# Graph attention layers: node maxima by a reversed scan instead of gathers, destination terms scattered before the tiles, one gather of 25 columns behind them

**Profiler page.** The page is one execution under the profiler, slowest core; times in us unless marked ns, Lnnn a source line. Parts: engine busy times, 40 slices in busy tenths (PEclk is TensorE's granted clock), DMA queues, the critical chain, the costliest instruction groups (busy, mean ns, idle before and its releaser), DMA issues.

```text
span 5328.9 us, 95246 instructions
## 1 busy us (share of the span) xinstructions
PE 3521.8 (66%) x22609; PEld 2666.3 (50%) x22610; DVE 3030.7 (57%) x7006; ACT 963.9 (18%) x1878; POOL 2831.8 (53%) x2908
## 2 busy tenths in 40 slices
PE   0666699999799999999665500666655530366655
PEld 0555445555577777776455500555555530355544
DVE  4999601111588888887559814444447972444434
ACT  0344400010244444443112100000002110000001
POOL 2000142000477777775137777777735777777770
PEclk9899899999899999999776655666666665556566
DMA  2200011000222222221225534566734552566661
GB/s 57 27 0 0 12 53 52 1 1 13 86 74 75 74 76 76 75 77 48 78 52 109 115 99 133 154 189 193 195 94 84 107 124 86 171 165 189 194 177 48
DMA packets 562065, 484.59 MB, mean 91 GB/s; under 512 B 192481, under 2 KB 468841, under 8 KB 559260
## 3 DMA queue, kind: packets, MB, share of 16 engines
q0 software_dynamic: 86864, 172.48, 13.6%
q1 hardware_dynamic: 395884, 172.96, 12.3%
q10 hardware_dynamic: 79200, 137.73, 8.4%
HBM read 337.28 MB, written 145.62 MB: 91 GB/s over the span
## 4 chain that ended last, share of the span: by engine, by line
PE 37%; POOL 31%; issue 15%; DVE 7%; DMA 3%; SPq 2%; ACT 1%; DVEq 1%; POOLq 0%; ACTq 0%; PEldq 0%
POOL mem L592 28%; PE ps L825 9%; PE ps L989 6%; PE ps L815 3%; PE ps L972 3%; PE ps L1025 3%; PE ps L1014 3%; POOL gat L592 2%; PE ps L711 2%; DVE rings L1512 1%; PE ps L740 1%; PE ps L746 1%; SPq L485 1%; PE ps L1007 1%; PE ps L734 1%
## 5 line engine op out<-in xcount | busy, mean ns | idle before, releaser
L592 POOL DMA_INDIRECT mem<-tab,srcI x1616 | 1641.7, 1016 | 690.6 <-issue 487.1
L785 PE MATMUL ps<-rings 128*128 128x128 f32 x3328 | 778.0, 406 | 450.1 <-DVE rings L1599 381.6
L592 POOL DMA_INDIRECT rings<-tab,srcI x832 | 848.4, 1020 | 303.7 <-issue 248.7
L785 PEld LDWEIGHTS ps<-rings 128*128 128x128 f32 x3328 | 668.6, 298 | 559.5 <-issue 559.2
L1584 DVE TENSOR_TENSOR rings<-iota,dloc 128x512 f32<-128x512 f32 x624 | 428.4, 687 | 656.4 <-PE ps L785 648.1
L825 PE MATMUL ps<-mem 128*128 128x512 fp8e4 (+1 forms) x2450 | 485.6, 361 | 24.3 <-ACT mem L1201 15.4
L815 PE MATMUL ps<-rings,mem 128*128 128x128 bf16 x4160 | 312.2, 234 | 163.3 <-DVE rings L1512 126.0
L989 PE MATMUL ps<-mem,rings 128*128 128x256 f32 x1664 | 413.9, 392 | 0.4 <-DVE mem L1735 0.4
L815 PEld LDWEIGHTS ps<-rings,mem 128*128 128x128 bf16 x4160 | 263.1, 105 | 212.4 <-DVE rings L1512 194.6
L825 PEld LDWEIGHTS ps<-mem 128*128 128x128 bf16 x2450 | 227.6, 99 | 277.6 <-issue 21.9
L614 POOL CAST mem<-mem 128x208 bf16<-128x208 f32 (+2 forms) x54 | 23.9, 443 | 641.0 <-issue 489.5
(11 more groups left out here) (309 smaller groups left out, 5354.4 us busy)
## 6 DMA issues: line engine op xcount, KB each, us to landing
rows_d<-mem SPq DMA_DIRECT2D x404, 256.0 KB
rings<-rows_d ACTq DMA_DIRECT2D x376, 256.0 KB
mem<-tab,srcI POOLq DMA_INDIRECT x1616
mem<-ea_d SPq DMA_DIRECT2D x188, 90.0 KB
rings<-tab,srcI POOLq DMA_INDIRECT x832
rings<-rows_d ACTq DMA_DIRECT2D x160, 64.0 KB
run<-mem ACTq DMA_DIRECT2D x4, 1612.0 KB, 6.7
mem<-seg_d ACTq DMA_DIRECT2D x2, 3224.0 KB, 11.5
```

The source lines that it names most:

```text
L592: pool.indirect_dma_start(dst, None, table, bass.IndirectOffsetOnAxis(index, 0)).then_inc(S(sem), 16)
L785: return pe.matmul(ps[:, bass.ds(place, P)], hot[:, u * P:(u + 1) * P], rows[:, u * P:(u + 1) * P], start=False, stop=False, skip_group_ch ...
```

**Starting point.**

- time, median of 3 runs: 5330.72 us (5322.05 to 5334.33)
- the profiled execution: 5330.72 us, span 5328.9 us
- busy: PE, DVE, ACT, POOL: 3521.8, 3030.7, 963.9, 2831.8 us
- chain that ended last, by line: POOL mem L592 28% of the span, the largest share
- first tile gather, layer one and two: 2744.56 and 4038.97 us
- gathers of the probabilities begin, layer one and two: 3318.70 and 4579.68 us
- final scaling (L1955) begins, layer one and two: 3944.64 and 5237.30 us

**Reference program.**

```python
h = (x @ W).reshape(n, HEADS, C)              # 4 heads of 32
a_src = (h * att_src).sum(-1)
a_dst = (h * att_dst).sum(-1)
a_edge = (e * att_edge).sum(-1)               # self-loops: mean over the node's edges
alpha = leaky_relu(a_src[src] + a_dst[dst] + a_edge, 0.2)
m = segment_max(alpha, dst, n)
alpha = exp(alpha - m[dst])
s = segment_sum(alpha, dst, n)
alpha = alpha / (s[dst] + 1e-16)
out = segment_sum(alpha[:, :, None] * h[src], dst, n) + bias
```

**Change tried.** The maxima are no longer gathered by node. After the forward running maximum, a second scan runs over the edges from the last to the first, with a carry across the partitions in the reversed direction, so that each edge holds its node's maximum. The scatter now brings the destination term and the self-loop term, which need no maximum; it stands ahead of the tile gathers. Its running sum over the edges is formed before the source terms arrive. The probabilities are gathered after tile 296. The node sums and the maxima are stored side by side and gathered by one set of 25 gathers (8 wide) behind the last tile; the self-loop's exponential follows that.

```diff
@@ GpSimd, per layer
-                pool.wait_ge(S("table_out"), 16 + 32 * (g + 1))
-                at = ZMAX_AT[g]
-                gather_tiles(g, 0, at)
-                pool.wait_ge(S("runmax_out"), 16 * (g + 1))
-                node_gather(zmax, run4_d[2 * g], "zmax_rows", 4)
-                gather_tiles(g, at, at + SEG_AFTER)
-                at += SEG_AFTER
-
                 pool.wait_ge(S("am"), 2 * g + 1)
                 pool.wait_ge(S("seg_zeroed"), 16)
                 for b in range(BUCKETS):
                     pool.indirect_dma_start(
                         seg_d, bass.IndirectOffsetOnAxis(start_i[:, b:b + 1], 0), am[:, b * 8:(b + 1) * 8], None,
                         bounds_check=EP - 1, oob_is_err=False).then_inc(S("seg_out"), 16)
-                gather_tiles(g, at, at + PROB_AFTER)
-                at += PROB_AFTER
+                pool.wait_ge(S("table_out"), 16 + 32 * (g + 1))
+                gather_tiles(g, 0, PROB_AT)
                 pool.wait_ge(S("p_out"), 16 * (g + 1))
 
                 for c in range(IBLK):
                     gather(prob_rows[:, c * 512:(c + 1) * 512], p_d[g].rearrange("(t e) h -> t (e h)", e=P),
                            item_i[:, IBLK + c:IBLK + c + 1], "prob_rows")
-                gather_tiles(g, at, at + SSEG_AFTER)
-                at += SSEG_AFTER
-                pool.wait_ge(S("runsum_out"), 16 * (g + 1))
-                node_gather(sseg, run4_d[2 * g + 1], "sseg_rows", 4)
-                gather_tiles(g, at, TQUADS * GROUP)
+                gather_tiles(g, PROB_AT, TQUADS * GROUP)
+                pool.wait_ge(S("run8_out"), 16 * (g + 2))
+                node_gather(seg8, run8_d, "seg_rows", 8)
@@ VectorE, the reversed carry
+            def across_back(dst):
...
+                link(vec.memset(carry[:, P:P + 1], -BIG))
+                link(vec.tensor_copy(small[:, 36:40], pen_until[:, 0:1].to_broadcast([P, 4])))
+                vec.tensor_copy(small[:, 32:36], dst[:, 0, 0:4]).then_inc(S("scan_last"), 1)
...
+                link(vec.tensor_copy(until, side[0:4, P:2 * P]))
+                vec.tensor_tensor_scan(carry[0:4, 0:P][:, ::-1], until[:, ::-1], side[0:4, 0:P][:, ::-1],
+                                       -BIG, ALU.add, ALU.max).then_inc(S("scan_carry"), 1)
...
+                for h in range(4):
+                    last = vec.scalar_tensor_tensor(dst[:, :, h], pen_until, carry_in[:, h:h + 1], dst[:, :, h],
+                                                    ALU.add, ALU.max)
@@ VectorE, per layer: the scatter's columns come ahead of find_sources
+                link(vec.tensor_tensor(amv[:, :, 4:8], asrc, aloop, ALU.add))
+                link(vec.tensor_tensor(pl, amv[:, :, 4:8], adst, ALU.add))
+                link(vec.scalar_tensor_tensor(pl, pl, 0.2, pl, ALU.mult, ALU.max))
+                vec.tensor_copy(amv[:, :, 0:4], adst).then_inc(S("am"), 1)
+
+                find_sources(g, asrc)
...
+                dve.wait_ge(S("fill_in"), 16 * (g + 1))
                 for h in range(8):
                     last = vec.tensor_tensor_scan(fill_v[:, :, h], keep[:], fill_v[:, :, h], 0.0, ALU.mult, ALU.add)
                 link(last)
                 link(across(fill_v, 8, False, ALU.mult, ALU.add, 0.0))
+                dve.wait_ge(S("scan_in"), 16 * (g + 1))
+                link(vec.tensor_tensor(z_v, z_v, ae_v[:, :, 4 * g:4 * g + 4], ALU.add))
+
+                for h in range(4):
+                    last = vec.tensor_tensor_scan(run_v[:, :, h], pen_keep, z_v[:, :, h], -BIG, ALU.add, ALU.max)
+                link(last)
+                link(across(run_v, 4, True, ALU.add, ALU.max, -BIG))
+                for h in range(4):
+                    last = vec.tensor_tensor_scan(run_v[:, ::-1, h], pen_next[:, ::-1], run_v[:, ::-1, h], -BIG, ALU.add,
+                                                  ALU.max)
+                link(last)
+                link(across_back(run_v))
+
+                top = fill_v[:, :, 4:8]
+                link(vec.tensor_tensor(top, top, run_v, ALU.max))
+                link(vec.tensor_tensor(top, top, fill_v[:, :, 0:4], ALU.add))
+                link(vec.scalar_tensor_tensor(top, top, 0.2, top, ALU.mult, ALU.max))
                 link(vec.tensor_tensor(z_v, z_v, fill_v[:, :, 0:4], ALU.add))
                 link(vec.scalar_tensor_tensor(z, z, 0.2, z, ALU.mult, ALU.max))
-                link(vec.tensor_tensor(z_v, z_v, fill_v[:, :, 4:8], ALU.subtract))
+                link(vec.tensor_tensor(z_v, z_v, top, ALU.subtract))
...
-                    last = vec.tensor_tensor_scan(run_v[:, :, h], keep[:], z_v[:, :, h], 0.0, ALU.mult, ALU.add)
+                    last = vec.tensor_tensor_scan(fill_v[:, :, h], keep[:], z_v[:, :, h], 0.0, ALU.mult, ALU.add)
                 link(last)
-                across(run_v, 4, False, ALU.mult, ALU.add, 0.0).then_inc(S("runsum"), 1)
+                across(fill_v, 4, False, ALU.mult, ALU.add, 0.0).then_inc(S("run8"), 1)
...
                 weighted_pass(1 + g, g)
-                dve.wait_ge(S("sseg_rows"), 16 * BUCKETS * (g + 1))
+                dve.wait_ge(S("seg_rows"), 16 * BUCKETS * (g + 1))
+                link(vec.tensor_scalar(cnt, has, 1.0, BIG, ALU.subtract, ALU.mult))
+                link(vec.tensor_tensor(zm, zm, wide(has, 4), ALU.mult))
+                link(vec.tensor_tensor(zm, zm, wide(cnt, 4), ALU.add))
+                link(vec.tensor_tensor(zm, zm, pl, ALU.max))
+                vec.tensor_tensor(pl, pl, zm, ALU.subtract).then_inc(S("am"), 1)
+                link(vec.tensor_tensor(sg, sg, wide(has, 4), ALU.mult))
                 dve.wait_ge(S("ploop"), g + 1)
-                link(vec.tensor_tensor(sg, sg, wide(has, 4), ALU.mult))
                 link(vec.tensor_tensor(sg, sg, pl, ALU.add))
@@ ScalarE, per layer
                 z_steps(act, [(copy_hot, 0)], 0)
+                act.wait_ge(S("seg_out"), 16 * BUCKETS * (g + 1))
+                act.wait_ge(S("run8_out"), 16 * (g + 1))
+                act.dma_start(fillw, seg_d.rearrange("(p j) h -> p (j h)", p=P)).then_inc(S("fill_in"), 16)
...
-                act.wait_ge(S("runsum"), g + 1)
-                act.dma_start(run4_d[2 * g + 1].rearrange("(p j) h -> p (j h)", p=P), run).then_inc(S("runsum_out"), 16)
+                act.wait_ge(S("run8"), 3 + g)
+                act.dma_start(run8_d.rearrange("(p j) h -> p (j h)", p=P), fillw).then_inc(S("run8_out"), 16)
```

More of the change, by code:

```diff
@@ L64 @@
 RW = D + HEADS
-ZMAX_AT = (316, 292)
-SEG_AFTER, PROB_AFTER, SSEG_AFTER = 8, 60, 60
+PROB_AT = 296
 BIG = 1e30
@@ L163, in gnn_kernel @@
         gat = sb("gat", [P, 24 * BUCKETS])
-        zmax, sseg, ploop, rs = (gat[:, 4 * i * BUCKETS:4 * (i + 1) * BUCKETS] for i in range(4))
+        seg8, (ploop, rs) = gat[:, 0:8 * BUCKETS], (gat[:, 4 * i * BUCKETS:4 * (i + 1) * BUCKETS] for i in (2, 3))
         am = gat[:, 16 * BUCKETS:24 * BUCKETS]
@@ L193, in gnn_kernel @@
         run8_d = dram("run8_d", [EP, 8])
-        run4_d = [dram(f"run4_{i}", [EP, 4]) for i in range(4)]
         p_d = [dram(f"p_{i}", [EP, 4]) for i in range(2)]
@@ L253, in gnn_kernel @@
         pen_keep = big[:, 6 * SLOT:6 * SLOT + RUN]
-        pen_still = big[:, 6 * SLOT + RUN:6 * SLOT + 2 * RUN]
+        pen_next = big[:, 6 * SLOT + 1:6 * SLOT + 1 + RUN]
+        pen_still, pen_until = (big[:, 7000 + i * RUN:7000 + (i + 1) * RUN] for i in range(2))
         prob_rows = big[:, SLOT:SLOT + IBLK * 512]
@@ L270, in gnn_kernel @@
         dot_sum = big[:, slot6 + 2 * GROUP * P:slot6 + 2 * GROUP * P + GROUP * MUL]
-        pT = edge[:, 0:4 * IPAD]
+        pT = big[:, 5 * SLOT:5 * SLOT + 4 * IPAD]
+        assert 4 * IPAD <= SLOT + RUN
         zhot = big[:, SLOT:SLOT + ZR * P].bitcast(BF16)
@@ L531, in _ @@
             load(src_tiles, io["src_tiles"], "scan_loads")
+            load(small[0:P - 1, 40:42].bitcast(I32), io["dst_ext"][RUN:P * RUN].rearrange("(p j) -> p j", j=RUN)[:, 0:2],
+                 "ends_in")
             def store_gat(g):
@@ L755, in small_turn, with small_turn_back @@
                 pe.transpose(side[:, 256:256 + k], carry[0:k, 0:P], ident[0:k, 0:k]).then_inc(S("scan_carryT"), 1)
+            def small_turn_back(n):
+                pe.wait_ge(S("scan_last"), n)
+                for i in range(2):
+                    last = pe.transpose(side[0:4, i * P:(i + 1) * P], small[:, 32 + 4 * i:36 + 4 * i], ident)
+                last.then_inc(S("scan_lastT"), 1)
+                pe.wait_ge(S("scan_carry"), n)
+                pe.transpose(side[:, 256:260], carry[0:4, 1:P + 1], ident[0:4, 0:4]).then_inc(S("scan_carryT"), 1)
             def clear():
@@ L1117, in _ @@
                 find_sources(g)
-                small_turn(2 + 3 * g, 4)
-                small_turn(3 + 3 * g, 8)
-                small_turn(4 + 3 * g, 4)
+                small_turn(2 + 4 * g, 8)
+                small_turn(3 + 4 * g, 4)
+                small_turn_back(4 + 4 * g)
+                small_turn(5 + 4 * g, 4)
```

(56 more changed lines are left out.)

**Effect.** The edit saved 1.7% of the run time.

The changed kernel takes 5238.77 us, median of 4 runs (5233.83 to 5244.31), against 5329.6 us of the kernel before in the same call (5322.05 to 5334.33): a ratio of 0.9831, 95% interval 0.9814 to 0.9848. That is 91 us less; 100 was forecast.

The account below looks back on a forecast made before the run. GpSimd's queue was taken to set each layer's end: 31 + 14 + 32 - 10 = 67 us, part given back at the probabilities, net 50 us per layer, 100 in all; 5230 us, range 5200 to 5268.

Parts of the forecast that it names:

- GpSimd's queue: Both attention layers: they end on GpSimd's back-to-back indirect DMAs, about 1.25 us each, so what leaves the queue counts.
- the three moves: GpSimd, per layer: maxima gathers dropped, scatters put in front, sums gathers put behind the last tile; 67 us gained.
- the scatters in front cost 18.5 us: GpSimd before the tiles: 25 scatters start before the table comes, so they cost about 18.5 us instead of 32.
- the tail grows from 28.5 to 38 us: Last tile gather to final scaling: 25 sums gathers of 32 us placed there lengthen it from 28.5 to 38 us.
- the backward scan at the forward one's price: VectorE after the source terms: four-head passes, two scans and two carries, take 6.4 to 7 us each.
- the source terms 18.6 us later: Arrival of the source terms: tiles start later, so terms come at about 4396.5 instead of 4377.9.
- GpSimd waits 15 us for the probabilities: GpSimd after 296 tiles: there near 4450, probabilities ready at 4465, so it waits some 15 us.
- The strongest loss that was named: Backward scan or reversed carry many times 1.75 us per head: 60 us more waiting per layer, about 5350 us; slower 0.04.

Follow-up runs that it names:

- second profile: Profile of the changed kernel, unaltered, run again in a later call: 5247.93 us, ratio 0.9836 to the kernel before.
- first profile: Profile of the changed kernel from its first call, against the kernel before: 5238.77 us, ratio 0.9831.

**Why the prediction was right, and which of its steps missed.**

The forecast was a gain of 50 us per layer, 5230 us in all; 45.5 us per layer and 5238.8 us were measured. A layer runs here from VectorE's copy of the destination terms to the last reciprocal.

**The main cause: GpSimd's queue.** In each attention layer GpSimd issues its indirect DMAs one behind the other, 1.25 us each where nothing holds them up, and the weighted pass needs the last tile of them. The change takes 25 gathers out of the queue, puts 25 scatters partly under the wait for the table, and puts 25 gathers behind the last tile. With 25 idle gathers put back into the queue of the changed kernel its ratio to the kernel before went from 0.983 to 0.9967: four fifths of the gain were gone (expected: 65 us; measured: about 70). With the gathers of sums and maxima back in mid-queue the ratio was 0.9923, 46 to 49 us slower, where 52 were expected. With the scatters behind the first 60 tiles it was 0.9893, 30 to 33 us slower with some 13 us of uncertainty, where 24 were expected. So the gain hangs on the queue, and each of these costs agrees, within its interval, with the queue time that was counted. They do not add up to the 91 us, as each was measured alone; and no run puts the gathers of the maxima themselves back, for which the 25 idle ones stand.

**The sum, redone from GpSimd's rows.** The prediction had 67 us per layer for the three moves and took some 17 off. By the rows the 50 gathers by node held the queue before the last tile for 63.3 us, the scatters cost 12 us less than the 32 us that they held the queue for in the kernel before, and the tail grew by 9 to 10 us: 65 and 66 us in the two layers. Given back were 20 and 21 us: the 808 tile gathers took 10 and 11 us longer in all, the gathers of the probabilities 3 us longer, and GpSimd waited 7 us for the probabilities. In a second profile of the changed kernel, held against the same profile of the kernel before, the moves stood at the same 65 to 66 us and 27 to 29 us were given back. So the moves were priced right, and what was missed lies in what is given back.

**Step: the scatters in front cost 18.5 us.** They delayed the first tile by 20 us: in layer two the last scatter ends at 4015.9, 35 us after the copy of the destination terms, where the first tile of the kernel before began 15.5 us after it. Right.

**Step: the tail grows from 28.5 to 38 us.** From the last tile gather at 5111.48 to the final scaling at 5149.25 it is 37.8 us. Right.

**Step: the backward scan at the forward one's price.** Four heads take 7.02 us both ways. The chain from the complete terms to the first gather of the probabilities took 66.6 us; 69 was forecast. Right.

**Step missed in size: the source terms 18.6 us later.** They came 27.6 us later in layer one (384.1 us after the copy instead of 356.5) and 28.9 us later in layer two. The prediction carried over only the late start of the tiles, not that the running sum of the scattered terms now falls into the gathers of the last tiles that bring terms. While VectorE runs such passes, a gather takes as long as one VectorE instruction. It is plainest in the longer passes behind the terms, here GpSimd and VectorE in layer one of the changed kernel, in three full passes:

```profile
3151.53 3.25 POOL L594 DMA_INDIRECT mem<-tab,srcI  x1 [0.30 <-issue]
3155.08 3.24 POOL L594 DMA_INDIRECT mem<-tab,srcI  x1 [0.30 <-issue]
3158.63 3.25 POOL L594 DMA_INDIRECT mem<-tab,srcI  x1 [0.30 <-issue]
```

```profile
3150.44 3.52 DVE L1959 TENSOR_TENSOR mem<-mem 128x3224 f32<-128x3224 f32 x1
3153.99 3.52 DVE L1960 TENSOR_TENSOR mem<-mem 128x3224 f32<-128x3224 f32 x1
3157.54 3.52 DVE L1961 SCALAR_TENSOR_TENSOR mem<-mem 128x3224 f32<-128x3224 f32 x1
```

One gather per instruction, 3.25 + 0.30 us, each ending 0.8 us after a VectorE instruction ends. The Trainium skill, page "SBUF — State Buffer", section "A bandwidth-pool intuition that's wrong (but worth ruling out)", says that a DMA issued by GpSimd beside a VectorE `tensor_copy` waits for its descriptors, which GpSimd cannot write until VectorE releases the port that the two share. Carried over to these passes, a gather beside back-to-back instructions takes one instruction's time, and the trace agrees: 3.55 us beside 3.52.

In the scans of 1.75 us per head a gather takes 1.42 + 0.30 us. With the running sum formed behind the terms instead, gathers in that stretch took 0.94 + 0.30 us, and the terms came 6.3 and 7.8 us earlier than in the changed kernel run beside it, some 6 us of that with GpSimd's waits for a ring slot taken off. That is most of the 9 to 10 us that were missing; the first tile, 20 us late and not 18.6, has another 1 to 2. It is not worth doing, as the chain behind them is then 28 us longer and the kernel took 5287.59 us against 5247.93.

**Step missed in size: GpSimd waits 15 us for the probabilities.** It waited 7.2 us in both layers of the first profile, 13.0 and 8.3 us in those of the second. The probabilities were some 8 us later than forecast in the first profile, but GpSimd was later still, since beside VectorE's chain it issued only 26 gathers in 60 us, where 1.25 us each would have made 48. The sum took off the waiting alone; that the gathers themselves would take some 13 us per layer more than in the kernel before was not in it. The smaller wait and the slower gathers together make up most of the difference between 50 and 45.5 us.

**Step missing: the weighted pass has a pace of its own.** The prediction had only GpSimd's queue set the end. In layer one of the kernel before the pass took 608.9 us from its columns (the probabilities laid out for it) to the reciprocal and waited just 8.8 us for rows: it was a second limit of the same length. A shorter queue alone would have met it there. The change escaped because it also started the pass earlier: the probabilities were gathered 451 us after the copy instead of 590 in layer one, and 450 instead of 556 in layer two. With that start put back to tile 384, and nothing else altered, the ratio was 0.9883 instead of 0.983: about 26 us of the 91 were lost, and the pass took 610.7 and 608.0 us and ended the layers. GpSimd then no longer waited for the probabilities, which a queue-only account counts as a gain of 14 us, and it bought nothing. That the forecast did not suffer from this limit is luck as far as its reasoning goes: it took the early start only as something that gives time back. What sets the pass's own pace was not tested. The strongest loss that was named, a backward scan many times slower than the forward one, was not seen.

**What to carry to other kernels.**

Where one engine issues small transfers back to back and everything else follows them, count the transfers up to the last one that somebody needs; one that moves behind it costs only what sticks out of the tail, and one that moves under a wait costs only what sticks out of the wait. Then ask what the next limit is: the consumer's own pace, measured from its start to its end with its waits for data taken off, tells whether it has to start earlier as well. A VectorE pass that is moved to an earlier place may in turn hold up the engine that sets the end, if it falls among that engine's transfers.

**What was not expected of the hardware.**

In this kernel GpSimd's indirect gathers fall into step with VectorE's instructions that read two operands from SBUF: 1.25 us alone, 1.72 us beside scans of 1.75 us, 1.57 us beside passes of 1.58 us, 3.55 us beside passes of 3.52 us. Beside a copy of 6.43 us out of PSUM and beside reductions of one operand (2.44 to 2.50 us) they stayed at 1.25 us. A scan along a reversed access pattern costs what the forward one does, 7.02 us for four heads of 806 elements.
